# A vision-transformer layer on eight cores: order of the first loads, and who splits x

### Which function is being tuned?

```python
def _L0_tok_ref(x, weight, weighted_sum):            # x: (8, 512, 256, 4)
    return jnp.einsum('bhid,oi,od->bho', x, weighted_sum, weight)
...
h = _L0_tok_ref(x, L0_tok_weight, L0_tok_weighted_sum)
h = jnp.concatenate([broadcast(cls_tok), h], axis=1)  # 513 tokens of width 256
h = h + _L0_attn_ref(_layernorm(h), WQ, WK, WV, WO)   # causal, 16 heads of 16
h = h + _L0_ffn_ref(_layernorm(h), router_w, router_b, w1, w2, lin2_w, lin2_b)  # 8 experts, top 2
```

### What does the change do?

x is loaded first, by SyncE, and ws and w_row are loaded by ScalarE's queue. The token weights are made in four steps (one for each d, two slices at once) in place of eight. All eight `x_lo` are made on VectorE. VectorE fills a tile with zeros at the start, and TensorE multiplies it 16 times into a bank that is not yet in use. `wtok` moves to another place of the memory, where `w1_in` ends up.

```diff
+WARM = 16
...
     for k in range(KX):
-        out += [("x", k)] + ([("wtok", k + 1)] if k + 1 < KX else []) + [("rest", k), ("tok", 0, k)]
+        out += [("x", k)] + ([("wtok", k // HT + 1)] if k % HT == 0 and k + HT < KX else []) + [("rest", k), ("tok", 0, k)]
...
-        ws_sb, wtok, at = overlay([("ws_sb", [P, HT, D], F32), ("wtok", [P, 2, D], F32)], [("at", [P, NT, D], F32)])
+        ws_sb, warm, at = overlay([("ws_sb", [P, HT, D], F32), ("warm", [P, 512], BF16)], [("at", [P, NT, D], F32)])
...
-        w1_in, g, g_hi, g_lo = overlay(
-            [("w1_in", [P, HT, NE * RK], F32)],
+        w1_in, wtok, g, g_hi, g_lo = overlay(
+            [("w1_in", [P, HT, NE * RK], F32), ("wtok", [P, 2, HT, D], F32)],
...
@@ tensor @@
                 if pair == 0:
-                    pe.wait_ge(wtok_split, k + 1)
-                    pe.wait_ge(x_odd_split if k % 2 else x_even_split, k // 2 + 1)
+                    pe.wait_ge(wtok_split, k // HT + 1)
+                    pe.wait_ge(x_split, k + 1)
...
+            pe.wait_ge(warm_set, 1)
+            for _ in range(WARM):
+                T.matmul(bank[4][:, :], warm[:, 0:P], warm[:, :], start=True, stop=True)
...
@@ sync @@
-            sp.dma_start(ws_sb[:, :, :], wsT.rearrange("(a p) o -> p a o", p=P)).then_inc(tok_w, 16)
-            for i, d in enumerate(W_LOADS):
-                sp.dma_start(w_row[:, d, :], wrow[:, d, :]).then_inc(wrow_in[i], 16)
-                for n in X_LOADS[i]:
-                    sp.dma_start(x_raw[:, n, :], ...).then_inc(x_in[x_load(n.start)], 16)
+            for n in X_LOADS:
+                sp.dma_start(x_raw[:, n, :], ...).then_inc(x_in[x_load(n.start)], 16)
...
@@ gpsimd @@
-            def rest(k):
-                if k % 2:
-                    pool.wait_ge(x_hi_ready, k + 1)
-                    G.tensor_tensor(x_lo[:, k, :], x_raw[:, k, :], x_hi[:, k, :].bitcast(F32), ALU.subtract).then_inc(x_odd_split, 1)
...
@@ scalar @@
-            def wtok_step(k):
-                act.wait_ge(wtok_ready, k + 1)
-                A.activation(wtok_hi[:, k, :], wtok[:, k % 2, :], ACT.Copy).then_inc(wtok_hi_ready, 1)
+            act.dma_start(ws_sb[:, :, :], wsT.rearrange("(a p) o -> p a o", p=P)).then_inc(tok_w, 16)
+            for i, d in enumerate(W_LOADS):
+                act.dma_start(w_row[:, d, :], wrow[:, d, :]).then_inc(wrow_in[i], 16)
+
+            def wtok_step(d):
+                act.wait_ge(wtok_ready, d + 1)
+                A.activation(wtok_hi[:, HT * d:HT * (d + 1), :], wtok[:, d % 2, :, :], ACT.Copy).then_inc(wtok_hi_ready, 1)
...
@@ vector @@
+            V.memset(warm[:, :], 0.0).then_inc(warm_set, 1)
...
-            def wtok_step(k):
-                if k == 0:
+            def wtok_step(d):
+                if d == 0:
                     dve.wait_ge(tok_w, 16)
-                if k in (0, HT):
-                    dve.wait_ge(wrow_in[k // HT], 16)
-                if k >= 2:
-                    dve.wait_ge(wtok_split, k - 1)
-                V.tensor_tensor(wtok[:, k % 2, :], w_row[:, k // HT, :], ws_sb[:, k % HT, :], ALU.mult).then_inc(wtok_ready, 1)
+                if d < 2:
+                    dve.wait_ge(wrow_in[d], 16)
+                else:
+                    dve.wait_ge(wtok_split, d - 1)
+                V.tensor_tensor(wtok[:, d % 2, :, :], w_row[:, d, :].rearrange("p (a o) -> p a o", a=1).broadcast_to([P, HT, D]), ws_sb[:, :, :],
+                                ALU.mult).then_inc(wtok_ready, 1)
 
             def rest(k):
-                dve.wait_ge(wtok_hi_ready, k + 1)
-                V.tensor_tensor(wtok_lo[:, k, :], wtok[:, k % 2, :], wtok_hi[:, k, :].bitcast(F32), ALU.subtract).then_inc(wtok_split, 1)
-                if k % 2 == 0:
-                    dve.wait_ge(x_hi_ready, k + 1)
-                    V.tensor_tensor(x_lo[:, k, :], x_raw[:, k, :], x_hi[:, k, :].bitcast(F32), ALU.subtract).then_inc(x_even_split, 1)
+                if k % HT == 0:
+                    d = k // HT
+                    dve.wait_ge(wtok_hi_ready, d + 1)
+                    V.tensor_tensor(wtok_lo[:, k:k + HT, :], wtok[:, d % 2, :, :], wtok_hi[:, k:k + HT, :].bitcast(F32), ALU.subtract).then_inc(wtok_split, 1)
+                dve.wait_ge(x_hi_ready, k + 1)
+                V.tensor_tensor(x_lo[:, k, :], x_raw[:, k, :], x_hi[:, k, :].bitcast(F32), ALU.subtract).then_inc(x_split, 1)
```

More of the change, by code:

```diff
@@ L297, in build @@
             sem(n) for n in ("tok_w", "cls_in", "wqk_loaded", "wv_loaded", "w1_loaded", "small_in", "w2_in", "lw_in"))
-        W_LOADS, X_LOADS = (slice(0, 1), slice(1, DD)), ((slice(0, 1), slice(1, 2)), tuple(slice(k, k + 2) for k in range(2, KX, 2)))
+        W_LOADS = (slice(0, 1), slice(1, DD))
+        X_LOADS = (slice(0, 1), slice(1, 2)) + tuple(slice(k, k + 2) for k in range(2, KX, 2))
         wrow_in = [sem(f"wrow_in{i}") for i in range(len(W_LOADS))]
@@ L304, in build @@
         wtok_ready, wtok_hi_ready, wtok_split = sem("wtok_ready"), sem("wtok_hi_ready"), sem("wtok_split")
-        x_hi_ready, x_even_split, x_odd_split = sem("x_hi_ready"), sem("x_even_split"), sem("x_odd_split")
+        x_hi_ready, x_split, warm_set = sem("x_hi_ready"), sem("x_split"), sem("warm_set")
         tok_full, h_ready = sem("tok_full"), sem("h_ready")
@@ L641, in _ @@
         def _(sp):
-            sp.dma_start(ws_sb[:, :, :], wsT.rearrange("(a p) o -> p a o", p=P)).then_inc(tok_w, 16)
-            for i, d in enumerate(W_LOADS):
-                sp.dma_start(w_row[:, d, :], wrow[:, d, :]).then_inc(wrow_in[i], 16)
-                for n in X_LOADS[i]:
-                    sp.dma_start(x_raw[:, n, :], xT[n.start * P:n.stop * P, :].rearrange("(k p) t -> p k t", p=P)).then_inc(x_in[x_load(n.start)], 16)
+            for n in X_LOADS:
+                sp.dma_start(x_raw[:, n, :], xT[n.start * P:n.stop * P, :].rearrange("(k p) t -> p k t", p=P)).then_inc(x_in[x_load(n.start)], 16)
             sp.dma_start(hn[:, CLS, :], cls_tok).then_inc(cls_in, 16)
@@ L764, in router @@
                     G.tensor_tensor(lg[:, 1, 0:2, :], euler[:, 0:2, :], lg[:, 1, 0:2, :], ALU.pow).then_inc(lexp_ready[1], 1)
-            does = {"consts": consts_step, "rest": rest, "cls1": cls1, "low": low, "h": h, "cwo": cwo, "shifted": shifted, "exp": exp_unit,
+            does = {"consts": consts_step, "cls1": cls1, "low": low, "h": h, "cwo": cwo, "shifted": shifted, "exp": exp_unit,
                     "wo": wo_step, "router": router}
```

### What does the profiler show before the change?

One profiled execution on the slowest core, in us unless ns is written; L12 is line 12 of the kernel. 1 busy time (PEld: TensorE's weight loads), 2 busy tenths in 40 slices (PEclk: granted clock), 3 DMA queues, 4 the chain that ended last, 5 costly groups with the idle time before them and its releaser, 6 DMA issues.

```text
span 177.2 us, 2948 instructions; the slowest of 8 cores (173.7 to 177.2 us)
## 1 busy us (share of the span) xinstructions
PE 144.3 (81%) x1078; PEld 121.7 (69%) x1078; DVE 106.9 (60%) x235; ACT 82.2 (46%) x165; POOL 60.5 (34%) x71
## 2 busy tenths in 40 slices
PE   0079975609999996998449899999999999999990
PEld 0068964609976984674238587767699999899980
DVE  0379998895556899887994986522336447211110
ACT  2356523302499974783112531499752513253340
POOL 7225553790005244773930540193301060000000
PEclk9999999985999999999956996999999999999997
DMA  3699305990000000000000000000000000010001
GB/s 89 192 366 309 83 0 143 296 267 9 0 2 4 0 0 4 8 0 0 11 0 0 0 0 4 0 4 4 0 0 4 0 0 2 4 60 0 4 0 59
DMA packets 6190, 8.53 MB, mean 48 GB/s; under 512 B 1376, under 2 KB 4000, under 8 KB 6176
## 3 DMA queue, kind: packets, MB, share of 16 engines
q1 hardware_dynamic: 5600, 8.27, 15.1%
q0 software_dynamic: 576, 0.07, 0.3%
HBM read 7.75 MB, written 0.53 MB: 47 GB/s over the span
## 4 chain that ended last, share of the span: by engine, by line
PE 61%; DVE 20%; issue 7%; DMA 5%; ACT 1%; SPq 1%; POOL 1%; DVEq 1%; ACTq 0%
PE bank L372 31%; PE bank L518 6%; DMA x_raw<-in_x 5%; PE bank L539 5%; PE bank L379 5%; PE bank L427 5%; PE bank L499 4%; DVE z L937 4%; DVE top L1047 3%; PE bank L471 2%; DVE wtok_lo L978 2%; DVE pick L947 2%; PE bank L495 2%; DVE stats L926 1%; POOL rstd L690 1%
## 5 line engine op out<-in xcount | busy, mean ns | idle before, releaser
L859 ACT ACTIVATE pt<-bank 128x512 f32<-128x512 f32 x40 | 22.3, 602 | 23.3 <-PE bank L518 22.7
L1047 DVE TENSOR_REDUCE top<-bank 128x1 f32<-128x384 f32 (+3 forms) x44 | 26.2, 633 | 2.8 <-PE bank L499 2.7
L518 PE MATMUL bank<-qs,ks 128*128 128x256 f32 (+1 forms) x96 | 17.9, 303 | 6.6 <-DVE top L1047 5.1
L518 PEld LDWEIGHTS bank<-qs,ks 128*128 128x128 f32 x96 | 14.5, 198 | 10.7 <-issue 7.7
L1142 DVE TENSOR_TENSOR g_lo<-g,g_hi 128x258 fp32r<-128x258 f32 (+1 forms) x16 | 6.8, 427 | 22.5 <-ACT g_hi L895 22.5
L499 PE MATMUL bank<-ks,qs 128*128 128x128 f32 (+3 forms) x64 | 20.1, 394 | 0.0
L372 PE MATMUL bank<-wtok_hi,x_hi 128*128 128x256 f32 x32 | 11.1, 347 | 10.4 <-DVE x_lo L981 9.6
L372 PE MATMUL bank<-tT_hi,w_hi 128*128 128x258 f32 (+1 forms) x64 | 18.8, 294 | 0.4 <-DVE tT_lo L921 0.4
L372 PE MATMUL bank<-tT_lo,w_hi 128*128 128x258 f32 (+1 forms) x64 | 18.1, 283 | 0.0
L372 PE MATMUL bank<-tT_hi,w_lo 128*128 128x258 f32 (+1 forms) x64 | 18.0, 282 | 0.0
L893 ACT ACTIVATE g<-bank 128x258 f32<-128x258 f32 (+1 forms) x16 | 6.2, 386 | 24.7 <-PE bank L372 24.7
(11 more groups left out here) (156 smaller groups left out, 388.5 us busy)
## 6 DMA issues: line engine op xcount, KB each, us to landing
w_raw<-in_w SPq DMA_DIRECT2D x1, 2048.0 KB, 9.7
x_raw<-in_x SPq DMA_DIRECT2D x3, 512.0 KB, 9.7
lw_raw<-in_lw SPq DMA_DIRECT2D x1, 1024.0 KB, 13.1
x_raw<-in_x SPq DMA_DIRECT2D x2, 256.0 KB, 6.4
wqk_in<-in_wqk SPq DMA_DIRECT2D x1, 512.0 KB, 11.1
w_in<-in_w SPq DMA_DIRECT2D x1, 512.0 KB, 11.9
w_row<-in_w_row SPq DMA_DIRECT2D x1, 384.0 KB, 7.5
out_h<-outT SPq DMA_DIRECT2D x2, 129.0 KB, 2.9
```

What stands on the lines that cost most here:

```text
L518: ins = T.matmul(ps[:, i * n:(i + 1) * n], ks[:, key_tile(h), kt * P:(kt + 1) * P], qs[:, h, q0:q0 + n], start=True, stop=True, skip_group ...
L859: A.activation(pt[:, u % PT_SLOTS, 0:n], ps[:, 0:n], ACT.Exp, scale=DK ** -0.5).then_inc(free, 1)
L1047: V.tensor_reduce(top[:, qt, h0:h0 + w], ps[:, 0:w * n].rearrange("p (h n) -> p h n", h=w), AX_X, ALU.max).then_inc(free, 1)
```

### How long did it take before?

| | value |
|---|---|
| time, median of 3 runs | 178.24 us (177.92 to 179.04) |
| profiled execution, span of the slowest core | 177.2 us (cores: 173.7 to 177.2) |
| TensorE busy | 144.3 us, 81% |
| VectorE busy | 106.9 us, 60% |
| ScalarE busy | 82.2 us, 46% |
| GpSimd busy | 60.5 us, 34% |
| HBM read, written | 7.75 MB, 0.53 MB |
| chain that ended last | PE 61%, DVE 20%, issue 7%, DMA 5% |

### What was expected?

The prediction took VectorE, released by w_row's second load, to set the pace of the touched stage. About 2 us earlier there, plus up to 0.5 us from less overlap, gave 178.24 - 2.3 = 175.9 us; predicted 176.0 us, range 174.4 to 178.2.

### Did it help?

The edit cost 1.0% of the run time.

The changed kernel took 180.01 us (median of 5 runs, 179.33 to 183.78) against 177.92 us for the kernel before, measured beside it: a ratio of 1.0101, 95% interval 1.0059 to 1.0144. In a later measurement the ratio of the same two kernels was 1.0054 (1.0025 to 1.0084). So the change makes the kernel slower, by half a per cent to one per cent.

What follows compares the result with a forecast made beforehand.

Steps and rivals of the forecast that it cites:

- VectorE sets the pace of the stage: In the stage the change touches, TensorE waits for data; VectorE works almost without a gap from 10.23 to 20.0 us.
- TensorE keeps up with a warm clock: TensorE's 96 products, 0.12 us apart, are 11.5 us of work; with a warm clock it keeps up with VectorE.
- this load would land between 8 and 10 us: w_row's second load, now beside x on the scalar queue, was estimated to land between 8 and 10 us.
- the sum: Whole kernel: 178.24 - 2.3 = 175.9 us, with VectorE free near 18 us, about 2 us before now.
- the other side: Weights compete with 2 MB of x, w_row lands near 12.5 us, kernel takes 180.2 us; slower by over 1%: 0.10.
- fifteen operations take 9 to 10 us: On VectorE, fifteen of 16 operations of 128x512 follow w_row's second load and take 9 to 10 us.
- the 2 us by which VectorE was to be free earlier: VectorE ends its weight and x_lo operations near 18 us, about 2 us before now.
- what follows moves forward whole, with up to 0.5 us more: VectorE's copies to pick and first statistics move forward whole; less overlap with GpSimd's subtractions may give up to 0.5 us.
- the gain reaches the end: After the first statistics the chain is unchanged, so a gain there should reach the kernel's end: 178.24 - 2.3 = 175.9 us.
- the zeros remove nothing from the path: The products on zeros alone take nothing off the path; no gain was counted for them.

### Why was the prediction wrong?

The main cause of the measured outcome is the late arrival of the second load of w_row, which releases VectorE's chain, brought about by the moved loads (x first on SyncE's queue, the weights on ScalarE's). With the loads moved and nothing else changed, the kernel took 1.36 us more than before (ratio 1.0065, 1.0029 to 1.0102). With the loads put back and all the rest of the change kept, it was faster than before (0.9922, 0.9889 to 0.9956). VectorE's part without the zeros is a gain of 0.7 us with either order of loads (with the old order its ratio was 0.9960, 0.9918 to 1.0003, so the gain is not quite clear of the noise by itself), and the two together leave +0.7 us; the whole change, with the zeros, was measured at +0.9 us in one comparison and at 1% in the other. The stage shows the same two terms in the profiled executions, as medians of the eight cores: the second wtok starts 1.8 us later, and the work from there to the end of the second normalisation takes 28.4 us in place of 29.7 us, so that the end is 0.6 us later (40.3 against 39.7 us).

- **That VectorE sets the pace of the stage, and that w_row's second load releases it: right.** In the changed kernel VectorE works without a gap from the second wtok to the statistics of pair 0. TensorE waits 7.39 us for the first x_lo.
- **That TensorE keeps up with a warm clock: it kept up, without the warm clock, and barely.** Its first products were 0.21 us apart and reached 0.12 us only 4.6 us later. Its sum for pair 0 had left the bank 0.36 us before VectorE began the statistics (median of the eight cores), where before the change it was 1.83 us, so taking the collision with GpSimd off VectorE as well could have moved the statistics by no more than that.
- **That this load would land between 8 and 10 us: the step that failed.** It was an estimate for which no working was given, and in the sum it let the load land no later than before; the sharing with x entered only as the way to the other side. The second wtok started at 10.4 to 12.8 us on the eight cores, with a median of 11.9 us, where before it was 9.4 to 10.7 us, median 10.1 us. In the order of before, 1.3 MB have to arrive up to and including this load (ws 0.26, w_row 0.52, x 0 and 1 0.52). The DMA rates of the page before sum to 1.75 MB up to 10.23 us (4.43 x 89 + 4.43 x 192 + 1.37 x 366 GB/s). After the change nothing holds x back, and they sum to 2.56 MB (4.44 x 126 + 4.44 x 190 + 3.30 x 351 GB/s) up to 12.18 us: most of the 2.1 MB of x was through by then. The Trainium skill says in "DMA: Bandwidth & Descriptors", section "Issuing engines are not separate DMA queues", that loads of different engines run on the same 16 DMA engines and interleave; the trace agrees, with the second w_row load taking 10.3 us to land from ScalarE's queue against 7.5 us from SyncE's, at the same peak rate of about 350 GB/s.
- **That fifteen operations take 9 to 10 us: right.** From the second wtok to the end of the slices it was 9.34 us (12.18 to 21.52). Before, the same stretch was 9.8 us: the new work is hardly shorter, since one fast engine now does what two did. So the 2 us by which VectorE was to be free earlier had to come from the load almost alone, and its own bounds (a landing at 8 to 10 us and 9 to 10 us of work) give 17 to 20 us, nothing to 3 us earlier, where the sum took 18.
- **That what follows moves forward whole, with up to 0.5 us more: right in sense, low in size.** From the end of the slices to the statistics of pair 0 it went from 4.83 us (20.03 to 24.86) to 3.99 us, 0.84 us less. The six copies to pick fell from 3.48 to 0.90 us, but the normalisation of the class token rose from 0.41 to 2.13 us, because GpSimd's subtraction for wqk (21.77 to 24.15 us before, 23.04 to 25.44 us now), which had met the copies, now meets it. The collision moved more than it went away. The Trainium skill's "SBUF — State Buffer", section "Who interferes with whom", says that such a pair of operations shares one pair of ports and that the one issued second is blocked; the trace agrees: z was issued 0.42 us after the subtraction and ended 0.15 us after it.
- **That the gain reaches the end: only in part.** With the loads put back, the second normalisation ended 1.7 us earlier than before (medians of the eight cores, 38.0 against 39.7 us), but the mean time fell by 0.7 us without the zeros and by 1.1 us with them. Of the 1.7 us, 1.3 us are the shorter work; the rest is that w_row, in the same place of the queue, happened to start the second wtok at 9.5 and 9.7 us in these two executions against 10.1 us. Behind 38 us the lead is not lost in them: the last product of TensorE ended at 170.0 and 170.3 us against 172.2 us (medians). Whether some of the 1.3 us is lost in the mean time is within the noise, and stays open. So even with w_row landing as before, the 2.3 us of the sum would have been about two to three times too large.
- **That the zeros remove nothing from the path: borne out.** With and without them the time differed by 0.37 us one way and 0.35 us the other way, neither clear of the noise.
- **The other side was named, and rightly:** the weights compete with x, the load lands near 12.5 us, and the kernel takes 180.2 us. It was 12.2 us on the profiled core (median of the eight 11.9 us) and 180.01 us. The closeness of the time is partly luck: it is the first measurement, 1.0% above the kernel before, and the second gave 0.5%. Slower by over 1% got a chance of 0.10, while the profile had the means to price this way: 2.1 MB at the 350 GB/s of the saturated stretch are 6 us of traffic, and the order of the queue had kept most of those bytes behind w_row.

### What carries over to other kernels?

A small load that gates the first long chain should not have large ones running beside it. Here it was issued 1 us earlier from a second queue and landed 1.8 us later, as the three quarters of x that had stood behind it were now issued beside it or ahead of it. That it belongs at the head of the only queue in use follows from this as an argument; no run had it there. Before reordering loads, ask of each one who waits for it, and how many bytes can pass ahead of it; here x was waited for 3.1 us and w_row 5.4 us, and the change sped up the former. When work is taken from an engine that blocks another, look at which later operation the next block will fall upon.

### What did the runs show of the hardware?

TensorE's clock was down again before the first data came. Sixteen products on zeros ended at 6.8 us, and 7.39 us later the tokenization products started 0.21 us apart, as they do without any zeros, and reached 0.12 us only 4.6 us later. The granted clock was 0.59 over 14 to 20 us, near the lower of its two levels, 1.2 of 2.4 GHz. The Trainium skill's "TensorE: Matmul & The Clock Gate", section "What's actually happening", has the array throttled by default and released by activity; the trace agrees. Where no change of level has been recorded yet, the profile prints 1.00: the run without zeros shows 1.00 over 14 to 20 us with its products 0.21 us apart until 19.66 us, so early in a kernel the spacing of the products is the better guide.

The first microseconds of DMA are slow and vary. The slowest cores of the eight profiled executions issued their first loads at about 0.8 us and moved 84 to 176 GB/s in the first 4.4 us and 153 to 229 GB/s in the next, against 283 to 379 GB/s in the third, so first loads priced at the full rate come out too early.

A large part of the spread between cores has nothing to do with this change. In the profiled execution of the kernel before, the end of the second normalisation lay within 0.9 us on the eight cores, and what followed it took 134.2 to 137.3 us, from core to core. The slowest core sets the time, so a shift of 1 us in the first stage has to be read over many runs and not in one profile.
